# Moving the shift, split, softmax-sum and token-norm steps of a six-stage decoder kernel from VectorE to TensorE and ScalarE, under new issue orders

## The chip, the cores and the metric

The kernel runs on one core of one Trainium2 chip. The metric is the device time of one execution in microseconds (us). Three runs of the kernel before took 1211.38, 1211.68 and 1213.33 us; the median is 1211.68 us.

## What is computed

The input is 32 sequences of 128 tokens with 128 channels, and a second set of the same shape, the context. Six layers follow one another, each with a residual sum and a layer norm behind it (float32 throughout):

```python
x = ln(x + mamba(x))                 # conv of 4 taps, SiLU, a scan over 128 steps with 16 states, gate
x = ln(x + window_attention(x, ctx)) # 16 heads of 8 channels, a window of 16 keys, softmax
x = ln(x + experts(x))               # 8 experts with the top 2 weighted, and a shared one
x = ln(x + self_attention(x))        # one causal head
x = ln(x + cross_attention(x, ctx))  # masked keys, softmax, then a merge product
x = ln(x + quantised_ffn(x))         # two products of rounded rows and ternary weights, GELU between
```

## The kernel before, in words

The 32 sequences are worked in 8 groups of NB = 4, so that a tile is 128 x 512 (T = 512). Each engine has one generator per stage, and each `yield` ends a step of it. The stages are `front_layer` (convolution, the B and C rows of the scan, the step sizes), `scan_layer` (16 states, each a decay on ScalarE, a drive, a scan and a read on VectorE, a sum on GpSimd), `gates_layer`, `keys_layer`, `window_layer` (window attention, and the gating of the experts at its end), `experts_layer` (experts and self-attention) and `cross_layer` (cross-attention and the feed-forward network).

Stages of different groups run side by side: while group g is in cross, group g+1 is in experts, g+2 in window and keys, g+3 in the scan and gates, g+4 in the front. The order in which one engine issues the steps of all these stages is written out by hand in tables: `FILL_SLOTS` for the first four rounds, `SLOTS` for the round with all stages (once, then a loop of three, then once without a front), `DRAIN_SLOTS` for the last three rounds, which have no scan. A number in a table is the place of a step in the engine's order. `together` merges the steps by these places. An engine does its instructions strictly in that order, and engines meet only at semaphores. `scan_layer` of VectorE ends with `start_group(g + 1)` (the copy `bc_split` at line 1343), so a round lasts from one such copy to the next.

The steps that the change touches:
- Softmax of the window (line 1412: maximum on VectorE; line 1414: the subtraction of the maximum, from the PSUM bank into `probs`; line 1071: the exponential on ScalarE, in place). This happens 8 times in a group, for 4 sequences and 2 halves of the heads.
- Softmax of self-attention (lines 1313 and 1315 in `shift`, 1131 exponential, 1321 to 1325 in `weigh`) and of cross-attention (1313, 1315, 1148, 1543, 1545).
- Splits of a float32 tile into three bfloat16 parts, which an exact product with 0/1 rows needs. For B and C in the front: line 977 rounds, 1331, 1334 and 1337 take the rests on VectorE, 989 and 991 copy them on ScalarE. For the weights of the experts: 1463, 1091, 1467, 1470, 1473, 1094, 1097.
- Norms over the channels of a token, `token_norm` (line 1517), twice in `cross_layer`, four instructions each.
- The table of functions of ScalarE is loaded by line 929 (`table`), and by the compiler where a function needs another one (the 25 loads at line 1019).

A float32 product of 512 columns on TensorE stands in the trace as two instructions (x2); a transpose or a bfloat16 product is one.

```python
for u in range(2):                                   # VectorE, window_layer
    heads = slice(u * PAIRS, (u + 1) * PAIRS)
    s = win_ps[u][:].rearrange("p (h k) -> p h k", k=KW)
    dve.tensor_reduce(top[:, heads], s, X, ALU.max).then_inc(sem("xs_top"), 1)
    dve.wait_ge(sem("xs_top"), g * (2 * NB) + 2 * b + u + 1)
    dve.tensor_tensor(probs[:, heads], s, top[:, heads].unsqueeze(2).broadcast_to([P, PAIRS, KW]),
                      ALU.subtract).then_inc(sem("xs_shift"), 1)
```

## Time and profile before

| | us |
|---|---|
| profiled execution, its own time | 1211.52 |
| its span, first to last instruction | 1209.8 |
| VectorE (DVE) busy | 1043.8 |
| TensorE (PE) busy | 869.4 |
| ScalarE (ACT) busy | 795.3 |
| GpSimd (POOL) busy | 571.7 |
| mean granted TensorE clock, share of 2.4 GHz | 0.836 |

Busy time is the time in which at least one instruction of the engine was under way, so that instructions that overlap at their ends are not counted twice there. A group of instructions, on the other hand, is given with the sum and the mean of its single durations. Shares over the whole span mix eleven rounds with different limits, so rounds have to be read one at a time. The granted clock is either 1.0 (2.4 GHz) or 0.5 (1.2 GHz) at a moment; a mean lies between.

### The profile page before, as it was taken

Reading aid. Unit: us, or ns where it says so; the run is one execution under the profiler, and the core shown is the slowest. Engines: PE = TensorE matmul, PEld = TensorE weight load, DVE = VectorE, ACT = ScalarE, POOL = GpSimd, SP = SyncE. Lnnn points to the kernel's source line nnn. Section 1 sums busy time; section 2 is a strip of 40 time slices with the busy share of each in tenths; the row PEclk is TensorE's granted clock in tenths of the full one; section 3 lists DMA queues with packets and bytes.
Section 4 is the critical chain, followed back from the end, with each engine's and each line's share of the span. In section 5 each row is a group of like instructions: output and inputs, shape, how many; then the busy total and the mean of one; then the engine's idle time right before and its main releaser. Section 6 shows DMA issues by size and latency. Waiting matters only on the chain. (4 is left out here: it accounts for less than half of the span.)

```text
span 1209.8 us, 15823 instructions
## 1 busy us (share of the span) xinstructions
PE 869.4 (72%) x5653; PEld 421.4 (35%) x5662; DVE 1043.8 (86%) x1505; ACT 795.3 (66%) x1165; POOL 571.7 (47%) x207
## 2 busy tenths in 40 slices
PE   6362786489748975898668974898577875987752
PEld 2120242134324432353334433443333333544331
DVE  4999898979998999899998999899998999476644
ACT  2553564387748775787758884887767674786733
POOL 4389584667454645365355636366336526200000
PEclk9575797589969996799869996899779686998975
DMA  6000000000000000000000000000000000000000
GB/s 166 1 9 0 9 10 1 9 9 2 1 0 20 1 1 0 27 12 1 1 26 11 0 0 0 26 11 0 0 18 12 1 1 9 12 1 9 12 9 9
DMA packets 29289, 13.56 MB, mean 11 GB/s; under 512 B 7512, under 2 KB 28848, under 8 KB 29232
## 3 DMA queue, kind: packets, MB, share of 16 engines
q1 hardware_dynamic: 17600, 8.77, 2.6%
q10 hardware_dynamic: 11632, 4.04, 1.3%
q8 instruction: 34, 0.56, 0.2%
q14 instruction: 23, 0.19, 0.1%
HBM read 10.71 MB, written 2.10 MB: 11 GB/s over the span
## 5 line engine op out<-in xcount | busy, mean ns | idle before, releaser
L512 POOL TENSOR_TENSOR y_sum<-y_sum,read 128x1024 f32<-128x1024 f32 x128 | 476.3, 3721 | 347.9 <-DVE read L1378 346.1
L1365 DVE TENSOR_TENSOR_SCAN state<-decay,drive 128x1024 f32<-128x1024 f32 x128 | 295.0, 2304 | 2.9 <-ACT decay L1019 1.3
L1019 ACT ACTIVATE decay<-delta,a_neg 128x1016 f32<-128x1016 f32 x128 | 144.4, 1137 | 55.5 <-DVE state L1365 43.3
L1354 DVE TENSOR_TENSOR drive<-du,b_ps 128x1024 f32<-128x1024 f32 x128 | 155.5, 1215 | 10.8 <-PE b_ps L625 8.6
L929 ACT ACT_TABLE_LOAD x118 | 151.4, 1283 | 12.4 <-issue 10.3
L1378 DVE TENSOR_TENSOR read<-state,c_ps 128x1024 f32<-128x1024 f32 x128 | 155.2, 1212 | 0.3
L521 POOL TENSOR_TENSOR k_heads<-kT,head_mask 128x1280 f32<-128x1280 f32 x32 | 82.5, 2577 | 143.3 <-PE win_ps L693 92.7
L628 PE MATMUL c_ps<-bc_split,sel 96*128 96x512 bf16 x128 | 59.4, 464 | 112.8 <-DVE read L1378 112.7
L628 PEld LDWEIGHTS c_ps<-bc_split,sel 96*128 96x128 bf16 x128 | 13.1, 102 | 172.2 <-DVE read L1378 147.1
L625 PE MATMUL b_ps<-bc_split,sel 96*128 96x512 bf16 x128 | 58.6, 458 | 18.4 <-DVE bc_split L1343 13.5
L693 PE MATMUL win_ps<-k_heads,qT 64*32 64x512 f32 x512 | 68.9, 608 | 0.0
L585 PE MATMUL last_ps<-xT,w_conv 128*128 128x512 f32 x128 | 61.0, 627 | 6.4 <-ACT xT L965 6.4
L1412 DVE TENSOR_REDUCE top<-win_ps 128x8 f32<-128x512 f32 x64 | 43.5, 680 | 14.3 <-PE win_ps L693 14.0
L800 PE MATMUL two_ps<-x,w_up 128*128 128x512 f32 x96 | 52.6, 630 | 2.1 <-DVE ak L1481 2.1
L1109 ACT ACTIVATE aq<-two_ps,up_col 128x512 f32<-128x512 f32 x56 | 38.5, 688 | 22.5 <-PE two_ps L800 20.6
L1481 DVE TENSOR_TENSOR ak<-aq,two_ps 128x512 f32<-128x512 f32 x48 | 32.6, 679 | 20.8 <-PE two_ps L805 20.8
L1071 ACT ACTIVATE probs<-probs 128x512 f32<-128x512 f32 x64 | 38.0, 626 | 14.6 <-DVE probs L1414 14.2
L1414 DVE TENSOR_TENSOR probs<-win_ps,top 128x512 f32<-128x512 f32 x64 | 44.3, 692 | 2.2
L702 PE MATMUL win_ps<-ident,probs 128*128 128x128 f32 x256 | 38.6, 292 | 8.5 <-ACT probs L1071 8.3
L684 PE MATMUL win_ps<-wt_xv,ctxT 128*64 128x128 f32 x512 | 44.1, 295 | 0.0
L802 PE MATMUL two_ps<-ak,w_down 128*128 128x512 f32 x84 | 43.8, 603 | 0.0
L1075 ACT ACTIVATE pT<-win_ps 128x512 f32<-128x512 f32 x64 | 35.8, 595 | 9.0 <-PE win_ps L702 8.9
(334 smaller groups left out, 1817.8 us busy)
## 6 DMA issues: line engine op xcount, KB each, us to landing
x_in<-in_x SPq DMA_DIRECT2D x8, 256.0 KB, 2.9
ctx_win<-in_ctx SPq DMA_DIRECT2D x8, 256.0 KB, 2.8
out_x<-out_tok SPq DMA_DIRECT2D x8, 256.0 KB, 2.2
ctx_tok<-in_ctx ACTq DMA_DIRECT2D x7, 256.0 KB, 2.9
last_tiles<-in_L_attn_conv_w SPq DMA_DIRECT2D x1, 512.0 KB, 5.0
last_tiles<-in_L_ffn_w ACTq DMA_DIRECT2D x2, 256.0 KB
w_down<-in_L_ffn_down_w ACTq DMA_DIRECT2D x1, 512.0 KB
w_up<-in_L_ffn_up_w SPq DMA_DIRECT2D x1, 512.0 KB, 6.5
```

What stands on the lines that cost most here:

```text
L512: pool.tensor_tensor(y_sum[:], y_sum[:], read[:, n % 2], ALU.add).then_inc(sem("y_sum"), 1)
L521: pool.tensor_tensor(k_heads[:], kT[:, b].unsqueeze(1).broadcast_to([P, PAIRS, PAD + L]), head_mask[:].unsqueeze(2).broadcast_to([P, PAIRS ...
L585: mm = pe.matmul(bank[:], w_conv[:, k, h * P:(h + 1) * P], xT[:, :, k:k + L], start=(k == 0), stop=(k == TAPS - 1))
L625: pe.matmul(b_ps[:], sel[:, n], bc_split[:], start=True, stop=True).then_inc(sem("b_ps"), 1)
L628: pe.matmul(c_ps[:], sel[:, NS + n], bc_split[:], start=True, stop=True).then_inc(sem("c_ps"), 1)
L693: mm = pe.matmul(win_ps[u][QB * c:QB * c + QB, :], qT[rows_u, b * L + QB * c:b * L + QB * c + QB], k_heads[rows_u, :, QB * c:QB * c + KW], ...
L800: pe.matmul(two_ps[1][:], w_up[:, i - 1], x2[:], start=True, stop=True).then_inc(sem("up_ps"), 1)
L929: act.preload_act_table_set(name)
L1019: act.activation(decay[:, n % 2, :, 1:], delta[:].rearrange("p h (b t) -> p (h b) t", b=NB)[:, :, 1:], ACT.Exp, scale=a_neg[:, n:n + 1]).t ...
L1354: dve.tensor_tensor(drive[:], du[:], b_ps[:].unsqueeze(1).broadcast_to(both), ALU.mult).then_inc(sem("drive"), 1)
L1365: dve.tensor_tensor_scan(state[:, n % 2].rearrange("p h t -> p (h t)"), decay[:, n % 2].rearrange("p s t -> p (s t)"), drive[:].rearrange( ...
L1378: dve.tensor_tensor(read[:, n % 2], state[:, n % 2], c_ps[:].unsqueeze(1).broadcast_to(both), ALU.mult).then_inc(sem("read"), 1)
```

## The change

The subtraction of the maximum in the window becomes a product on TensorE: the maximum is negated as it is reduced, and the identity times the broadcast maximum is added onto the scores in PSUM (`lower`); ScalarE's exponential then reads PSUM. In self- and cross-attention the maximum goes into the exponential as a bias, and the exponential adds up its own row sum, one instruction for each of the 4 sequences. The two splits are taken off VectorE: in the front TensorE subtracts the rounded part in PSUM with a constant of -1 blocks (`less_b`), and ScalarE copies; in the gating the split is made before the transposes, on 128 x 32 values. Both token norms go to ScalarE as scale and bias. All three order tables are written anew for TensorE, ScalarE, VectorE and, but for the drain, GpSimd. In the layers of the last group alone, `keep_clock` issues products of constants, whose result is not used, ahead of TensorE's waits: 4, 8, 6, 2 and 4 of them at five places behind the experts in `experts_layer`; and in `cross_layer` 5 ahead of the scores, 10 ahead of the transposes of the weights, 2 ahead of the weighted sum, 18 ahead of the transposes of `ri`, 4 ahead of the first product of the feed-forward network, 22 ahead of the transposes of its activations, and 3 in each of the four steps of its second product. `front_layer` of VectorE is gone, and `start_group(0)` moves into `prep_layer`. The exponential of cross-attention is changed like that of self-attention, and the norm that gives `out_tok` like that of `x5`; the diff shows one of each.

```diff
@@ TensorE
+            def keep_clock(bank, count):
+                for _ in range(count):
+                    pe.matmul(bank[:], ident_b[:], band_b[:].unsqueeze(1).broadcast_to([P, PAIRS, KW]), start=True, stop=True)
...
@@ TensorE, front_layer
+                for part, (name, src) in enumerate((("bc_hi", bc_next), ("bc_mid", bc_mid))):
+                    yield
+                    pe.wait_ge(sem(name), g + 1)
+                    pe.matmul(last_ps[0][0:SPLIT, :], less_b[:, part], src[:], start=False, stop=True, skip_group_check=True
+                              ).then_inc(sem("bc_rest"), 1)
...
-                        pe.wait_ge(sem("bc_rest"), g * 3 + 1)
+                        pe.wait_ge(sem("bc_next"), g + 1)
...
@@ TensorE, window_layer
+                def lower(b, u):
+                    pe.wait_ge(sem("xs_top"), g * (2 * NB) + 2 * b + u + 1)
+                    pe.matmul(win_ps[u][:], ident[:], top[:, u * PAIRS:(u + 1) * PAIRS].unsqueeze(2).broadcast_to([P, PAIRS, KW]),
+                              start=False, stop=True, skip_group_check=True).then_inc(sem("xs_shift"), 1)
...
                 for b in range(NB):
-                    mm = pe.transpose(win_ps[1][0:SPLIT, b * L:(b + 1) * L], comb3[:, b].rearrange("p r e -> p (r e)"),
-                                      ident[:])
+                    pe.transpose(win_ps[0][0:EXPERTS, b * L:(b + 1) * L], lg[:, b], ident[:])
+                for b in range(NB):
+                    mm = pe.transpose(win_psb[1][0:SPLIT, b * L:(b + 1) * L], comb3[:, b].rearrange("p r e -> p (r e)"),
+                                      ident_b[:])
...
@@ TensorE, cross_layer
+                if last:
+                    keep_clock(win_ps[0], 18)
                 pe.wait_ge(sem("ri"), g + 1)
...
@@ ScalarE, front_layer
+                act.wait_ge(sem("bc_rest"), g * 2 + 1)
+                act.activation(bc_next[32:64, :], last_ps[0][32:64, :], ACT.Copy)
+                act.activation(bc_mid[64:96, :], last_ps[0][64:96, :], ACT.Copy).then_inc(sem("bc_mid"), 1)
+                yield
+                act.wait_ge(sem("bc_rest"), g * 2 + 2)
+                act.activation(bc_next[64:96, :], last_ps[0][64:96, :], ACT.Copy).then_inc(sem("bc_next"), 1)
...
@@ ScalarE, window_layer
-                        act.activation(p, p, ACT.Exp, scale=float(HD) ** -0.5).then_inc(sem("probs"), 1)
+                        act.activation(probs[:, u * PAIRS:(u + 1) * PAIRS], win_ps[u][:].rearrange("p (h k) -> p h k", k=KW),
+                                       ACT.Exp, scale=float(HD) ** -0.5).then_inc(sem("probs"), 1)
...
-                act.activation(comb_split[32:64, :], comb_rest1[32:64, :], ACT.Copy)
...
-                act.activation(comb_split[64:96, :], comb_rest2[64:96, :], ACT.Copy).then_inc(sem("comb_split"), 1)
...
@@ ScalarE, experts_layer
-                act.activation(self_w[:], self_w[:], ACT.Exp, scale=float(D) ** -0.5).then_inc(sem("self_exp"), 1)
+                for b in range(NB):
+                    mm = act.activation(self_w[:, b], two_ps[1][:, b * L:(b + 1) * L], ACT.Exp, scale=float(D) ** -0.5,
+                                        bias=self_top[:, b:b + 1], accum_out=self_sum[:, b:b + 1])
+                mm.then_inc(sem("self_exp"), 1)
...
@@ ScalarE, cross_layer
+                act.wait_ge(sem("ss1"), g + 1)
+                for b in range(NB):
+                    mm = act.activation(x5[:, b], last_ps[0][:, b * D:(b + 1) * D], ACT.Identity, scale=rs[:, b:b + 1],
+                                        bias=token_off[:, b:b + 1])
+                mm.then_inc(sem("x5"), 1)
...
@@ VectorE, shift and weigh
-                dve.tensor_tensor(dst, src, top[:].unsqueeze(2).broadcast_to([P, NB, L]), ALU.subtract
-                                  ).then_inc(sem(name + "_shift"), 1)
+                if scale == 1.0:
+                    dve.tensor_reduce(top[:], src, X, ALU.max, negate=True).then_inc(sem(name + "_shift"), 1)
+                else:
+                    dve.tensor_reduce(top[:], src, X, ALU.max).then_inc(sem(name + "_step"), 1)
+                    dve.wait_ge(sem(name + "_step"), steps + 1)
+                    dve.tensor_scalar(top[:], top[:], -scale, None, ALU.mult).then_inc(sem(name + "_shift"), 1)
...
-                dve.tensor_reduce(total[:], w, X, ALU.add).then_inc(sem(name + "_step"), 1)
...
@@ VectorE, window_layer
-                        dve.tensor_tensor(probs[:, heads], s, top[:, heads].unsqueeze(2).broadcast_to([P, PAIRS, KW]),
-                                          ALU.subtract).then_inc(sem("xs_shift"), 1)
+                        dve.tensor_reduce(top[:, heads], s, X, ALU.max, negate=True).then_inc(sem("xs_top"), 1)
...
-                dve.tensor_tensor(comb_rest1, win_ps[1][0:SPLIT, :], comb_split[:], ALU.subtract).then_inc(sem("comb_rest"), 1)
...
-                dve.tensor_copy(comb_mid, comb_rest1).then_inc(sem("comb_rest"), 1)
...
-                dve.tensor_tensor(comb_rest2, comb_rest1, comb_mid, ALU.subtract).then_inc(sem("comb_rest"), 1)
+                dve.tensor_copy(comb3[:, :, 0, 0:EXPERTS], lg[:]).then_inc(sem("gating"), 1)
+                dve.tensor_tensor(score[:], lg[:], comb3[:, :, 0, 0:EXPERTS], ALU.subtract).then_inc(sem("gating"), 1)
+                dve.tensor_copy(comb3[:, :, 1, 0:EXPERTS], score[:]).then_inc(sem("gating"), 1)
+                dve.tensor_tensor(comb3[:, :, 2, 0:EXPERTS], score[:], comb3[:, :, 1, 0:EXPERTS], ALU.subtract
+                                  ).then_inc(sem("comb3"), 1)
...
@@ VectorE, cross_layer
-                token_norm(1, x5, by_batch(last_ps[0][:]), "x5")
+                dve.scalar_tensor_tensor(token_off[:], mv[:, :, 0], -1.0, rs[:], ALU.mult, ALU.mult).then_inc(sem("ss1"), 1)
...
-                token_norm(2, out_tok, merged, "out_tok")
+                dve.scalar_tensor_tensor(token_off[:], mv[:, :, 0], -1.0, rs[:], ALU.mult, ALU.mult).then_inc(sem("token_off"), 1)
```

## Rows read from the trace of the kernel before

**Rows 1.** The page's first part: busy time of each engine over the span.

```profile
PE 869.4 (72%) x5653; PEld 421.4 (35%) x5662; DVE 1043.8 (86%) x1505; ACT 795.3 (66%) x1165; POOL 571.7 (47%) x207
```

**Rows 2.** Busy time in windows, one round each: PE, PEld, DVE, ACT, POOL, clock.

```profile
36.40:118.60 82.20, 37.08 (x70) 11.89 (x70) 80.27 (x69) 39.18 (x41) 63.24 (x15) 0.62 0.01 3
118.60:231.70 113.10, 74.15 (x538) 31.37 (x538) 101.73 (x102) 57.86 (x79) 73.94 (x22) 0.74 0.02 5
231.70:354.30 122.60, 94.13 (x623) 42.10 (x624) 110.54 (x118) 83.38 (x109) 73.64 (x21) 0.86 0.02 5
...
622.70:755.80 133.10, 102.17 (x705) 50.76 (x705) 125.94 (x182) 97.88 (x144) 67.55 (x20) 0.88 0.03 8
...
889.00:1026.60 137.60, 102.45 (x682) 51.39 (x683) 125.57 (x180) 91.99 (x135) 67.64 (x20) 0.79 0.03 9
1026.60:1110.30 83.70, 73.59 (x630) 38.85 (x631) 52.72 (x127) 63.76 (x107) 9.30 (x4) 0.95 0.03 8
1110.30:1161.80 51.50, 40.17 (x166) 21.08 (x165) 30.14 (x80) 37.45 (x63) 0.00 (x0) 0.93 0.05 12
1161.80:1209.80 48.00, 17.19 (x76) 12.46 (x77) 20.37 (x64) 16.37 (x35) 0.00 (x0) 0.57 0.02 6
```

**Rows 3.** Waits in one round of the loop, 622.7 to 755.8 us.

```profile
DVE ak L1481 <- PE two_ps L805: 3.1, 3, 1.4
...
PE c_ps L628 <- DVE read L1378: 9.3, 3, 3.6
```

**Rows 4.** VectorE's groups by shape, whole run: count, busy us, mean ns, idle before.

```profile
L1414 DVE TENSOR_TENSOR probs<-win_ps,top 128x512 f32<-128x512 f32 x64 | 44.3, 692 | 2.2
...
L1315 DVE TENSOR_TENSOR self_w<-two_ps,self_top 128x512 f32<-128x512 f32 x8 | 5.5, 691 | 0.3
...
L1467 DVE TENSOR_TENSOR attT<-win_ps,comb_split 96x512 f32<-96x512 f32 x8 | 5.3, 669 | 0.0
...
L1334 DVE CAST bc_mid<-resid_scan 96x512 bf16<-96x512 f32 x8 | 3.7, 464 | 0.0
...
L1453 DVE SCALAR_TENSOR_TENSOR lg<-rank,score 128x32 f32<-128x32 f32 x8 | 1.5, 192 | 0.3
```

**Rows 5.** VectorE's timeline: start us, duration us, instruction.

```profile
919.34 0.69 DVE L1414 TENSOR_TENSOR probs<-win_ps,top 128x512 f32<-128x512 f32 x1
919.95 0.68 DVE L1412 TENSOR_REDUCE top<-win_ps 128x8 f32<-128x512 f32 x1
...
1177.30 1.36 DVE L1517 TENSOR_SCALAR last_tiles<-last_ps,mv,rs 128x128 f32<-128x128 f32 x4
```

**Rows 6.** Chain of waits, in order of time: start us, us, engine, tile, line.

```profile
1080.15 0.44 PE win_ps L742 x4
...
1112.30 0.86 PE b_ps L778 x2
...
1158.27 2.07 PE two_ps L534 x2
```

**Rows 7.** ScalarE's groups by shape, whole run.

```profile
L1148 ACT ACTIVATE last_tiles<-last_tiles 128x512 f32<-128x512 f32 x8 | 5.0, 623 | 2.5 <-DVE last_tiles L1315 2.5
...
L1156 ACT ACTIVATE last_tiles<-last_ps,cross_sum 128x128 f32<-128x128 f32 x32 | 9.1, 369 | 8.5 <-PE last_ps L873 8.4
...
L1198 ACT ACTIVATION_READ_ACCUMULATOR last_tiles<-last_tiles 128x1 f32 x32 | 6.0, 188 | 0.0
```

**Rows 8.** ScalarE's groups by shape, loop round 622.7 to 755.8 us: loads of function tables.

```profile
L929 ACT ACT_TABLE_LOAD x15 | 19.2, 1283 | 0.3
...
L1019 ACT ACT_TABLE_LOAD x3 | 3.8, 1283 | 0.1
```

**Rows 9.** TensorE's timeline in the last round, with its waits in brackets.

```profile
1169.16 2.07 PE L873 MATMUL last_ps<-ctx_tok,last_tiles 128*128 128x128 f32 x8 [0.69 <-ACT last_tiles L1151]
...
1181.75 1.11 PE L892 MATMUL last_ps<-ident,last_tiles 128*128 128x128 f32 x4 [6.68 <-DVE last_tiles L1563]
...
1195.61 0.61 PE L909 MATMUL last_ps<-w_t,hqT 128*128 128x128 bf16 x4 [0.78 <-ACT hqT L1206]
```

246 lines of the change are left out of this document (127 added, 119 removed).

## Prediction

> **What bounds the kernel now.** I read the page's first part, then the rounds one by one, then what VectorE waits for in one round, and last the chain of waits at the end, where VectorE is no longer full.
>
> On the page VectorE is busiest, with 1043.8 us of 1209.8 [rows 1]. The rounds say where this counts [rows 2]. In a round of the loop VectorE is busy for 125.9 of 133.1 us, TensorE for 102.2, ScalarE for 97.9 and GpSimd for 67.6; the other three rounds with all seven stages and the same VectorE work look alike. So VectorE lacks only 7.2 us of being the whole round, and the longest of its waits there are 3.1 us for products of the experts [rows 3]. TensorE meanwhile waits 9.3 us for reads of the scan [rows 3]: it is the follower. In the three rounds that fill the pipeline VectorE is busy for 80.3 of 82.2, 101.7 of 113.1 and 110.5 of 122.6 us; in the last round with a scan 125.6 of 137.6. In the three drain rounds this turns: VectorE 52.7 of 83.7 and TensorE 73.6; then 30.1 of 51.5; then 20.4 of 48.0, with the clock at 0.57 of full [rows 2]. There no engine is full but the first round's TensorE, and the chain of dependent steps sets the time.
>
> **VectorE, per group.** An instruction's duration overlaps the next one's: the subtraction of 0.69 us is followed 0.61 us later [rows 5]. So a removed instruction is worth its duration less 0.08 us, or at most its duration.
> - Window: 8 subtractions of 0.692 us [rows 4]: 4.9 to 5.5 us.
> - Front split: a subtraction (0.661), a cast (0.464, [rows 4]) and a subtraction (0.678): 1.6 to 1.8 us.
> - Gating split: 0.669 [rows 4] + 0.562 + 0.685: 1.7 to 1.9 us. Added are four small steps of some 0.19 us [rows 4] for one of 0.21; with the gap between dependent steps, 0.6 to 0.75 us.
> - Softmax of self and cross: two subtractions (0.691 [rows 4] and 0.692) and two sums (0.684 and 0.685), less one small step of 0.17: 2.3 to 2.6 us.
> - Token norms: a set of four takes 1.36 us [rows 5], the other 1.11: 2.3 to 2.5 us. Added: two small steps, 0.4 us.
>
> Low end 12.8 - 1.15 = 11.6 us, high end 14.3 - 1.0 = 13.3 us. I take 12.0, near the low end, because the spacing was read from the timeline itself. VectorE then has 114 us in a loop round.
>
> **TensorE, per group.** The lowering is a float32 product of 512 columns, a pair of instructions: 0.86 us where the clock is up, as the pair at 1112.30 us [rows 6]; eight make 6.9 us. The front's two small products and the gating's eight transposes for four add about 0.6 us, at the price of 0.44 us for four transposes [rows 6]. So 102.2 becomes 109.7 us. This is the price of the change, and in a round of 122 us it leaves TensorE 12 us of idle time where it had 31. What covers it is idle time that was spent waiting for VectorE; if that cover is gone, each of the 7.5 us is paid.
>
> **ScalarE, per group.** Two exponentials of 0.62 become four each. A piece of 128 columns costs 0.369 us by itself [rows 7], and four of them 1.14 us together; each accumulator read is 0.188 [rows 7], of which about half shows. So +0.9 us for each of the two. Two norms of four pieces add 2.6 us. The eight window exponentials read PSUM instead (+0.05 each). The front adds one copy (+0.5), the gating loses two (-1.26). Following the steps through the new tables, a loop round changes the function table 16 times where it did 18 times (15 and 3), at 1.283 us each [rows 8]: -2.6 us. Sum +1.4 us, so 99 us: no bound.
>
> The Trainium skill, "ScalarE: Activation LUTs", section "Rules for kernel authors", speaks against the norms' move: adds and multiplies belong on VectorE, which is faster per element. By its figures an ACTIVATE with two pointer operands over 128 elements is an estimate of 0.39 us start to start, which would make the two norms 3.1 us for the 2.6 above, and the round's sum +1.9 instead of +1.4. Neither changes the bound here, since the row of ScalarE has 35 us to spare in a round [rows 2].
>
> **Round by round.**
> - Start up to 36.4 us: the front's chain swaps VectorE hops for TensorE and ScalarE hops; 0, between -1 and +1.
> - First scan: only a front split: -1.6 us.
> - Second: window, front and gating, 7.7 us less on VectorE, but it has 11.4 us of waits that stay or grow: -6.5.
> - Third: the same and self-attention, 8.8 us less: -8.
> - The four rounds with everything: -12.0 on VectorE, +1 given back. The wait that grows is the one for the experts' products [rows 3], since TensorE has 7.5 us more to do in a shorter round. -11 each, **-44**.
> - Last scan, no front: 10.4 us less: -9.5.
> - First drain round: TensorE is busy for 73.6 of 83.7 us [rows 2], so here the eight lowerings count. Between +6.9 (all paid) and -2.6 (all hidden, and two table loads fewer in ScalarE's order): **+3**, about the middle.
> - Second drain round: the last group's normalisation and projections run slowly. A product pair takes 2.07 us there and 0.86 us elsewhere [rows 6]; the constant products can bring two or three such steps to the short price: -2.5, between +2 and -4.
> - Last round: in the chain the four-fold transposes and products take 2.07, 1.11 and 0.61 us [rows 9] where the fast forms elsewhere took 0.89, 0.44 and 0.40. With the others alike and the four steps of the last product (0.62 each) this is 5.9 us. Against it the exponential in pieces (+0.9, less 0.7 for the subtraction), and the norms' hop to ScalarE (+0.4 and +0.5), rounded up for the semaphores: net **-4**.
>
> The sum is -1.6 - 6.5 - 8 - 44 - 9.5 + 3 - 2.5 - 4 = -73.1 us. Against the profiled execution's own 1211.5 (its span and 1.7 us around it; the median of the runs is 1211.7, so nothing needs adjusting) this gives **1138 us**.
>
> **Rivals.**
> 1. *VectorE stays as well fed as it is.* If its idle time does not grow, the loop gives 12 each and the other scan rounds 1.6 + 7.7 + 8.8 + 10.4, together -76.5; the drain costs nothing and the last rounds bring 8. About 1127 us; with rows at the high end of 13.3 us, another 5 to 6 us, 1121. For it: idle of 7 us among 180 instructions shows how well one order can do [rows 2]. Against it: three engines near 100 us or above are harder to pack than one.
> 2. *TensorE becomes a second bound.* Its waits for ScalarE are not VectorE's doing; if some 15 us of its 31 us stay, a round is 109.7 + 15 = 125 us, -8 each. With the other rounds cut likewise (-1.6, -4, -6, -7), the drain at +6 and the end at -4, the sum is -49: 1163 us. For it: 77% busy before the addition. Against it: part of its busy time is products on the slow clock, which a fuller round would shorten.
> 3. *The lowering blocks TensorE's queue* (slower). `lower` waits on the maximum in the middle of TensorE's strict order, and behind it stand the spreads of B and C for the scan, so each wait of it reaches VectorE's scan again. If all of TensorE's 31 us of waits stay, a full round is 102.2 + 31 + 7.5 = 140.6 us: five such rounds +37, the drain +7.5, the end -7: about 1249 us. It turns into a loss from the point at which TensorE's remaining waits pass 133 - 109.7 = 23.4 us in a round. Against it: the 9.3 us for reads [rows 3] follow VectorE and must shrink with it.
> 4. *The constant products hold the chain up instead.* at the lower clock one takes about 0.43 us: 18 take 7.7 us in a wait of 6.68, and three take 1.3 us in one of 0.78 [rows 9]. Summed, the end is 5 to 7 us longer, not 4 shorter: 1148 us. The Trainium skill, "TensorE: Matmul & The Clock Gate", section "What's actually happening", says that activity releases the throttle, so these products would raise the clock; the slow rows behind TensorE's waits [rows 9] agree as far as they go, but none shows filler in a wait.
>
> That the change does not do what it says (the removed steps return elsewhere on VectorE) is excluded by the diff, but all relief could be lost in a worse order: then about 1211 us.
>
> **How the numbers follow.** My forecast, with the variant of rival 4 inside it (1124 to 1152): 0.45. Rival 1, 1105 to 1124: 0.20. Rival 2, 1152 to 1185: 0.25. Relief all lost, or little left of it: 0.03 for no change, 0.01 just short of it. Rival 3 or another loss: 0.06. A measurement of this kernel can tell about 0.2% from no change, 2.4 us. So faster 0.91, same 0.03, slower 0.06. The range from 1109 to 1170 takes in most of rival 1 (0.17), the forecast and most of rival 2 (0.18): 0.80.
>
> **What would show it.** Right: rounds of 121 to 123 us between two `bc_split` copies, VectorE at 113 to 115 us busy in each, TensorE near 110, ScalarE near 99 with 16 table loads; a first drain round no more than 7 us longer; in the last round, transposes of `ri` in 0.44 and not 1.11 us. Wrong: VectorE waiting over 12 us in a round, for products behind a `lower` (rivals 2 and 3); a last round of 50 us with constant products running when a wait ends (rival 4).

## The result and the profile after

| | before | after |
|---|---|---|
| median of 20 runs each, us | 1211.88 (1209.39 to 1213.33) | 1216.97 (1211.98 to 1225.84) |
| profiled execution, us | 1211.5 | 1214.26 |
| its span, us | 1209.8 | 1212.5 |

The ratio is 1.006, with a 95% interval of 1.0043 to 1.0078: slightly slower, where 1138 us had been forecast. The changed kernel's 20 runs fall into two halves, ten of 1212.0 to 1215.1 us (mean granted clock 0.857 to 0.862) and ten of 1218.8 to 1225.8 us (0.850 to 0.860), so its median lies between them, and the profile is of a run of the faster half. The page's first part, after, beside [rows 1]:

```profile
PE 945.4 (78%) x5935; PEld 458.6 (38%) x5935; DVE 962.3 (79%) x1348; ACT 813.1 (67%) x1321; POOL 567.7 (47%) x208
```

VectorE lost 81.5 us of work and TensorE gained 76. Both engines are now at 78 to 79%, and the kernel is no shorter. Where the time stands is seen by round (from one `bc_split` copy to the next; the last line is everything behind the last scan). The columns are those of [rows 2]:

```profile
32.59:116.75 84.16, 35.84 (x72) 11.72 (x72) 78.36 (x66) 42.83 (x46) 63.19 (x15) 0.64 0.01 3
116.75:221.01 104.26, 73.93 (x560) 32.05 (x560) 95.07 (x91) 58.22 (x79) 73.85 (x21) 0.83 0.02 6
221.01:340.27 119.26, 98.96 (x644) 45.08 (x644) 105.29 (x107) 82.24 (x113) 72.44 (x22) 0.89 0.02 5
...
613.78:749.56 135.78, 112.90 (x727) 56.38 (x727) 116.33 (x162) 99.78 (x163) 66.57 (x20) 0.88 0.03 9
...
886.64:1026.81 140.17, 111.95 (x719) 56.09 (x720) 118.90 (x168) 97.86 (x161) 66.62 (x20) 0.83 0.03 9
1026.81:1212.50 185.69, 150.75 (x975) 78.69 (x973) 81.88 (x233) 122.09 (x252) 9.29 (x4) 0.93 0.03 9
```

Against the same cuts of the kernel before (first copy at 36.37; rounds of 82.22, 113.09, 122.63; 134.62, 133.81, 133.09, 133.12 for the four rounds with everything; 137.70; 183.15):

| part | forecast, us | measured, us |
|---|---|---|
| start | 0 | -3.8 |
| first scan | -1.6 | +1.9 |
| second | -6.5 | -8.8 |
| third | -8 | -3.4 |
| four rounds with everything | -44 | +11.7 |
| last scan | -9.5 | +2.5 |
| drain and last round | -3.5 | +2.5 |
| sum | -73.1 | +2.7 |

Two of the rounds that fill the pipeline took the relief (12.2 us together); the four rounds with all stages gave nearly as much back (11.7). In one of them VectorE is busy for 116.3 us, where it was 125.9 [rows 2], and idle for 19.5, where it was 7.2. What it waits for there (engine, tile, releaser: us in total, times, longest), beside [rows 3]:

```profile
DVE ak L1525 <- PE two_ps L823: 5.0, 4, 2.6
DVE top L1462 <- PE win_ps L699: 2.9, 5, 1.0
DVE y_sum L1438 <- issue: 1.8, 1, 1.8
DVE self_top L1379 <- PE two_ps L849: 1.3, 1, 1.3
DVE token_off L1630 <- ACT rs L1214: 1.2, 2, 0.6
...
PE c_ps L634 <- DVE read L1428: 5.2, 2, 2.8
...
PE win_ps L706 <- DVE top L1462: 0.3, 1, 0.3
```

The reader is to see many small waits, none over 2.6 us, most of them for products of TensorE or for ScalarE; and that TensorE loses only 0.3 us in front of a lowering (L706). The group of the eight lowerings (busy us, mean ns, idle before):

```profile
L706 PE MATMUL win_ps<-top,ident 128*128 128x512 f32 x16 | 8.1, 606 | 0.3 <-DVE top L1462 0.3
```

The chain of waits shows why VectorE waits. From 660.2 to 693.6 us it runs through TensorE alone (start, us, tile and line):

```profile
660.20 1.12 PE win_ps L706 x2
661.33 3.58 PE last_ps L586 x8
...
677.39 0.86 PE win_ps L706 x2
...
679.97 0.86 PE win_ps L706 x2
...
692.60 0.99 PE win_ps L699 x8
```

and in the window of that stretch TensorE has no idle time at the upper clock (1.00 is 2.4 GHz), while VectorE is busy for 28.55 of 33.40 us:

```profile
660.20:693.60 33.40, 33.40 (x272) 14.95 (x273) 28.55 (x35) 24.34 (x37) 21.64 (x6) 1.00 0.00 0
```

The round's mean had hidden this. TensorE was idle for 31 us of a round before, but not there. In the kernel before the same stretch of the round was full on both engines, TensorE 33.78 and VectorE 34.25 us of 35.20:

```profile
667.30:702.50 35.20, 33.78 (x276) 14.94 (x275) 34.25 (x46) 27.05 (x37) 23.55 (x7) 1.00 0.00 0
702.50:755.80 53.30, 28.70 (x186) 16.39 (x184) 51.80 (x83) 34.61 (x57) 26.09 (x7) 0.77 0.00 0
```

Of TensorE's 31 us of idle time 24.6 lie behind that stretch, in the last 53 us of the round (the second line), where only the last batch's two lowerings of eight fall.

The chain goes on through the rest of the changed kernel's round. Added up over the whole round of 135.8 us it runs for 75.5 us on TensorE, 28.9 on ScalarE and 18.9 on VectorE; for 11.3 us the engine waited for nothing that the profile shows. Behind the full stretch it passes through the projections of self-attention, the maximum of its scores on VectorE, the four steps of the feed-forward network's second product, and then the spread of C (`c_ps`), which stands behind those steps in TensorE's order, to the scan's last steps:

```profile
716.98 2.07 PE two_ps L837 x2
719.05 1.71 PE two_ps L838 x2
...
723.82 0.70 DVE self_top L1379
...
733.69 0.61 PE last_ps L950 x4
734.29 0.43 PE c_ps L634
...
737.54 2.21 DVE state L1415
```

The projections run there on the lower clock (mean granted clock 0.51 from 717.0 to 722.4 us; 2.07 us for a pair of a size that takes 0.86 in the stretch). VectorE's twelfth scan of the round starts 93.5 us after the round's start, where it started after 94.4; the thirteenth starts after 113.3, where it started after 106.9. In the new order it stands behind the maximum of self-attention's scores, in the old order ahead of it. This is read from one chain, and no run here moves that step.

### The profile page after: what moved, and what is told of

Read it like the earlier page. It is cut to its first block, busy times and chain, and to the rows that moved or that the text cites. A ratio compares the mean times of both kernels' runs of the same rounds, so it can differ in the third digit from the quotient of the medians.

```text
span 1212.5 us, 16349 instructions
## 1 busy us (share of the span) xinstructions
PE 945.4 (78%) x5935; PEld 458.6 (38%) x5935; DVE 962.3 (79%) x1348; ACT 813.1 (67%) x1321; POOL 567.7 (47%) x208
## 4 chain that ended last, share of the span: by engine, by line
PE 46%; ACT 17%; DVE 13%; issue 5%; ACTq 0%; DVEq 0%
ACT L970 4%; PE win_ps L699 3%; PE last_ps L586 3%; PE two_ps L818 3%; DVE read L1428 3%; DVE state L1415 3%; PE win_ps L690 2%; PE win_ps L706 2%; ACT decay L1064 2%; PE two_ps L820 2%; ACT hqT L1254 2%; PE last_ps L957 2%; PE win_ps L713 1%; PE c_ps L634 1%; PE last_ps L950 1%
## 5 line engine op out<-in xcount | busy, mean ns | idle before, releaser
L509 POOL TENSOR_TENSOR y_sum<-y_sum,read 128x1024 f32<-128x1024 f32 x128 | 471.1, 3681 | 386.1 <-DVE read L1428 379.0
L1415 DVE TENSOR_TENSOR_SCAN state<-decay,drive 128x1024 f32<-128x1024 f32 x128 | 303.3, 2369 | 4.5 <-ACT decay L1064 3.2
L970 ACT ACT_TABLE_LOAD x106 | 136.0, 1283 | 12.0 <-issue 10.1
L706 PE MATMUL win_ps<-top,ident 128*128 128x512 f32 x128 | 63.8, 609 | 2.1 <-DVE top L1462 2.1
L1148 ACT ACTIVATE aq<-two_ps,up_col 128x512 f32<-128x512 f32 x56 | 38.4, 687 | 23.7 <-PE two_ps L818 21.6
L1115 ACT ACTIVATE probs<-win_ps 128x512 f32<-128x512 f32 x64 | 37.3, 596 | 25.2 <-PE win_ps L706 24.2
```

Of the source, the lines that this page charges most:

```text
L509: pool.tensor_tensor(y_sum[:], y_sum[:], read[:, n % 2], ALU.add).then_inc(sem("y_sum"), 1)
L706: pe.matmul(win_ps[u][:], ident[:], top[:, u * PAIRS:(u + 1) * PAIRS].unsqueeze(2).broadcast_to([P, PAIRS, KW]), start=False, stop=True, s ...
L970: act.preload_act_table_set(name)
L1415: dve.tensor_tensor_scan(state[:, n % 2].rearrange("p h t -> p (h t)"), decay[:, n % 2].rearrange("p s t -> p (s t)"), drive[:].rearrange( ...
```

## Experiments

Median, ratio to the kernel before with its 95% interval, the four rounds with everything, and of the third of them busy time of VectorE and TensorE and granted clock. For the kernel before the row is 1211.88; 134.6, 133.8, 133.1, 133.1; 125.9, 102.2, 0.88. For the changed kernel 1216.97; 136.8, 136.8, 135.8, 137.1; 116.3, 112.9, 0.88.

| run | us | ratio | rounds, us | VectorE | TensorE | clock |
|---|---|---|---|---|---|---|
| e1_shift_on_vector | 1255.7 | 1.033 to 1.038 | 139.7 137.1 139.6 139.9 | 122.9 | 110.7 | 0.84 |
| e2_lower_in_bf16 | 1228.9 | 1.008 to 1.020 | 139.1 133.1 137.1 136.2 | 116.3 | 110.1 | 0.86 |
| e3_no_constants | 1220.9 | 1.007 to 1.013 | 136.7 136.8 136.7 135.5 | 116.8 | 113.5 | 0.86 |
| e4_old_order | 1319.0 | 1.085 to 1.091 | 150.4 150.1 150.4 153.3 | 117.3 | 112.2 | 0.89 |
| f1_before_no_shift | 1204.0 | 0.992 to 0.996 | 134.4 133.6 133.4 133.3 | 123.5 | 103.5 | 0.88 |
| f2_before_lowering | 1270.4 | 1.045 to 1.051 | 147.2 143.8 143.5 146.4 | 123.6 | 111.8 | 0.88 |
| f3_constants_in_tail | 1224.2 | 1.009 to 1.013 | 136.8 136.9 137.1 138.7 | 115.8 | 116.8 | 0.90 |
| f4_constants_bf16_lower | 1226.6 | 1.012 to 1.015 | 137.2 136.3 136.4 136.5 | 117.6 | 115.2 | 0.89 |
| g1_before_one_tap | 1222.5 | 1.006 to 1.011 | 136.9 138.6 136.9 136.7 | 126.5 | 104.3 | 0.84 |
| g5_before_one_tap_no_shift | 1215.3 | 1.001 to 1.004 | 136.9 137.0 138.2 136.5 | 123.8 | 104.3 | 0.83 |
| g3_after_no_shift | 1239.2 | 1.016 to 1.025 | 139.6 137.0 139.8 139.9 | 116.5 | 111.1 | 0.84 |
| g4_tail_relief | 1252.6 | 1.033 to 1.036 | 137.3 140.4 140.0 140.0 | 123.1 | 103.9 | 0.88 |
| h1_one_tap_constants | 1221.3 | 1.007 to 1.011 | 137.3 136.7 136.6 136.6 | 126.6 | 103.8 | 0.85 |
| h5_one_tap_no_shift_constants | 1214.2 | 1.003 to 1.005 | 136.3 136.3 136.5 136.5 | 123.7 | 105.4 | 0.84 |
| h2_after_no_shift_constants | 1234.5 | 1.019 to 1.025 | 140.1 136.7 136.6 136.5 | 116.5 | 109.4 | 0.87 |
| h4_tail_relief_early_free | 1232.3 | 1.017 to 1.021 | 137.4 136.8 136.5 136.5 | 123.1 | 102.3 | 0.90 |
| i1_before_less_vector | 1198.3 | 0.987 to 0.991 | 135.9 133.0 132.8 134.6 | 119.9 | 105.8 | 0.87 |
| h3_before_end_constants | 1205.0 | 0.994 to 0.997 | 135.8 133.7 133.5 133.6 | 125.8 | 103.4 | 0.88 |

The theories carry the names that the expectations gave them as they came up; each expectation says what its theory expects. In e1, e2, e4, f2, g1, g4 and h4 none of the times that were expected came true.

### The changed kernel, one part undone

**The subtraction back on VectorE**, no lowering, everything else as changed:

```
-    lower(b, u): pe.matmul(win_ps[u][:], ident[:], top[...], start=False, ...)
+    dve.tensor_tensor(probs[:, heads], s, top[...], ALU.subtract)
```

> The changed kernel with the window's subtraction back on VectorE and no lowering product; everything else, the new order too, as changed. Theory 1 (TensorE is full in the window's stretch of each round, and the eight lowerings of 0.86 us lengthen just that stretch): VectorE gets 5 us more per round, TensorE 7 us less, and a loop round falls from 136.5 to 127-130 us; the time is 1165-1185 us. Theory 2 (the new order itself is what costs): rounds stay at 134-140 us, the time 1205-1225 us, since VectorE has more to do in the same order.

It came out 3.6% above the kernel before, and above the changed kernel. TensorE's busy time of the third full round fell by 2.2 us although 8.1 us of lowering were gone, and the second round went from 104.3 to 119.6 us, with a clock of 0.69 where it had been 0.83. So the lowering is not simply a price that can be handed back.

**The lowering's operands in bf16** (one instruction each for two; the exponentials are shifted by a rounded maximum):

```
-        top = sb("top", [P, HEADS])          pe.matmul(win_ps[u][:], ident[:], top...
+        top = sb("top", [P, HEADS], BF16)    pe.matmul(win_ps[u][:], ident_b[:], top...
```

> The changed kernel with the negated maximum rounded to bfloat16 as it is written, so that the lowering is one bfloat16 product (about 0.22 us start to start) and not a float32 pair (0.86); a shift that is the same for a whole row cancels in the softmax. Theory 1: 5 us less per round on TensorE in its full stretch, a loop round of 129-132 us, the time 1170-1190 us. Theory 2: rounds move by 1 us or less, the time 1210-1220 us.

Rounds of 133.1 to 139.1 us, no shorter on the whole, the kernel 1.4% slower than before; the second round again 116.9 us at 0.69. Less TensorE work did not help here either, at a clock that was lower again (0.86 in the third full round for 0.88).

**No constant products:** `for _ in range(count)` in `keep_clock` becomes `range(0)`.

> The changed kernel without the constant products in the last group. If they hold the chain up more than the clock gives back: the last two rounds, 50.0 and 52.5 us, get shorter by 3-6 us together, the time 1208-1214 us. If they do what they can: the end is 3-8 us longer, 1220-1226 us. Both theories of the loop expect its rounds unchanged at 136-137 us.

The rounds stayed, and all behind the last scan took 191.4 us for 185.7: the constants are worth 5.7 us by these two profiles (the medians of the runs differ by 3.9). TensorE in the last round, without them (start, us, instruction, in brackets the wait):

```profile
1186.96 1.11 PE L927 MATMUL last_ps<-ident,last_tiles 128*128 128x128 f32 x4 [7.01 <-DVE last_tiles L1605]
...
1203.04 0.61 PE L950 MATMUL last_ps<-w_t,hqT 128*128 128x128 bf16 x4 [0.78 <-ACT hqT L1254]
1203.44 1.06 PE L957 MATMUL last_ps<-ident,last_tiles 128*128 128x128 f32 x4
```

and with them, in the changed kernel:

```profile
1177.02 4.05 PE L532 MATMUL win_ps<-band_b,ident_b 128*128 128x512 bf16 x18
1184.20 1.12 PE L927 MATMUL last_ps<-ident,last_tiles 128*128 128x128 f32 x4 [3.14 <-DVE last_tiles L1605]
...
1201.19 0.40 PE L950 MATMUL last_ps<-w_t,hqT 128*128 128x128 bf16 x4
1201.43 0.61 PE L957 MATMUL last_ps<-ident,last_tiles 128*128 128x128 f32 x4
```

The three constants in each short wait bring the last product's steps from 0.61 and 1.06 to 0.40 and 0.61 us. The 18 in the long wait end 3.14 us too early in this run: the transposes behind it are as slow with them, 1.12 us at a granted clock of 0.50, as without, 1.11. That does not make them useless. In the kernel before with the same constants (the last run below) they end 2.79 us ahead of the wait's end, and the transposes take 0.66 us at a clock of 1.00:

```profile
1171.97 4.05 PE L535 MATMUL win_ps<-band_b,ident_b 128*128 128x512 bf16 x18
1178.81 0.66 PE L914 MATMUL last_ps<-ident,last_tiles 128*128 128x128 f32 x4 [2.79 <-DVE last_tiles L1591]
```

**The old order** under the changed work (the three tables of before, with places added for the new steps):

```
-    FILL_SLOTS, SLOTS, DRAIN_SLOTS as changed
+    as before; the steps that are new stand between their old neighbours
```

> All parts of the change, lowering and constants too, but the steps issued in the order of the kernel before; added steps stand between the old neighbours (the lowerings between the scores and the transposes, the front's small products behind the B and C product, the x5 step ahead of the convolution's SiLU). Theory 1: the order matters little, since TensorE is full in the stretch of the window under either, 1205-1240 us with rounds of 135-140. Theory 2: without the new order the relief of VectorE shows, rounds of 125-131 us, 1160-1195 us.

1319 us, 8.8% slower. The new places were set by hand, so this says that the change needed a new order, and not how much of the result the order is.

### The kernel before, with work taken out

**No subtraction of the window's maximum** (the exponential reads the raw scores; the shift is left out):

```
-    dve.tensor_reduce(top...).then_inc(sem("xs_top"), 1); dve.tensor_tensor(probs..., ALU.subtract)
+    dve.tensor_reduce(top...).then_inc(sem("xs_shift"), 1)
```

> The kernel before, in its own order, with the window's subtraction left out altogether (the exponential reads the unshifted scores from PSUM; the softmax is the same but for overflow): 5 us less per round on VectorE, nothing added anywhere. Theory A (VectorE bounds a round of the kernel before, as the prediction said): a loop round falls from 133.1 to 128-129 us, the time to 1175-1185 us. Theory B (rounds are as long as TensorE's queue and clock make them, and VectorE is busy because it is given that time): rounds stay within 1.5 us, the time is 1203-1215 us.

5.5 us less on VectorE, nothing added anywhere, and the four rounds with everything are where they were. The gain of some 7 us is in the rounds with fewer stages (113.1 to 109.8 in the second, 137.7 to 135.3 in the last scan).

**The same subtraction replaced by the lowering, in the order of before:** `lower(b, 0)` and `lower(b, 1)` between `score` and `turn`.

> The kernel before, in its own order, with the subtraction as a product on TensorE, between the scores and the transposes. Theory A: TensorE has 31 us to spare in a round, so nearly all of VectorE's relief shows, 1180-1195 us. Theory B: the product lands in the stretch in which TensorE is full, rounds get 3-8 us longer, 1225-1260 us.

143.5 to 147.2 us a round. In the old order, at places set by hand, the lowering costs 10 to 13 us of a round, more than its own 8.1.

**One of the convolution's four taps,** TensorE's work in the full stretch:

```
-    for k in range(TAPS): mm = pe.matmul(bank[:], w_conv[:, k, ...], ..., stop=(k == TAPS - 1))
+    for k in range(1):    mm = pe.matmul(bank[:], w_conv[:, k, ...], ..., stop=True)
```

> The kernel before with one of the front convolution's four taps: six of its eight products of a round are left out, so its output is another. They stand in a row in the stretch of the round where TensorE has no idle time: 5.3 of its 7.0 us go (profile before: x16 in 7.03 us). Theory B (TensorE alone paces that stretch): a loop round falls from 133.4 to 128 to 129 us, the kernel by 30 us or more. Theory D (TensorE and VectorE both fill it, 32.6 and 33.6 us of 34, and share the pace): below 2 us of a round, VectorE's waits there stay below 2 us. Theory A (VectorE alone paces it): nothing, the same as D here; the run without the subtraction already speaks against A.

All theories missed: the round got some 3.6 us longer. A round cut into slices of ten microseconds shows where TensorE lost time. Before, in the fifth to seventh slice:

```profile
662.70:672.70 10.00, 10.00 (x38) 3.67 (x38) 9.66 (x14) 8.56 (x12) 5.55 (x3) 1.00 0.00 0
672.70:682.70 10.00, 9.97 (x120) 4.51 (x118) 9.97 (x11) 9.65 (x14) 5.07 (x2) 1.00 0.00 0
682.70:692.70 10.00, 8.71 (x97) 4.02 (x89) 9.90 (x13) 7.74 (x12) 8.82 (x3) 1.00 0.00 0
```

with one tap, in the fifth and sixth:

```profile
669.50:679.50 10.00, 7.56 (x40) 2.52 (x36) 8.98 (x14) 7.98 (x11) 5.50 (x3) 1.00 0.00 0
679.50:689.50 10.00, 7.45 (x95) 4.92 (x96) 8.99 (x10) 8.04 (x12) 5.89 (x2) 0.66 0.00 0
```

TensorE, with less to do, idles for 2.4 us of the fifth slice; in the next the clock has fallen (0.66 is a mix of 1.2 and 2.4 GHz), and its remaining products there take longer. So TensorE's busy time of this round is 104.3 us for 102.2, with 5.3 us of products gone, and VectorE's idle time 10.4 for 7.2.

**Both cuts together:**

> The kernel before with both cuts: one tap of the convolution and no subtraction of the row maximum (the exponential reads the raw scores); its output is another. TensorE loses 5.3 us and VectorE 5.5 us of a round in the same stretch. Theory D (both engines share the pace there): a loop round falls by 4 to 5.5 us, to 128 to 129.5, while each cut alone gives below 2. Theory B: the same as the one tap alone. If both cuts together give nothing, neither engine's amount of work paces that stretch, and the chain from scores to attended values through four engines does (theory C).

136.5 to 138.2 us: the same as one tap alone. Theory D, that the two engines share the pace and must be relieved together, finds no support here. But the clock dipped in this run too (0.54 in the sixth slice), so that it would also fail with the clock held up is not shown.

**Some ten microseconds of VectorE's work out, nothing put in its place** (left out: the window's subtractions, subtraction and sum of both softmaxes, the three steps that split the gate's weights):

```
-    dve.tensor_tensor(dst, src, top..., ALU.subtract)      (window, self, cross)
-    dve.tensor_reduce(total[:], w, X, ALU.add)             (self, cross)
-    comb_rest1, comb_mid, comb_rest2: subtract, cast, subtract
```

> The kernel before with VectorE work left out and nothing put in its place: the window's 8 subtractions, the subtraction and the sum of both softmaxes, and the three steps that split the gate's weights (ScalarE copies other data there); some 9 us of VectorE's 126 in a round, none on TensorE or ScalarE, and the output is another. The prediction's premise (VectorE's work sets the round): a loop round of 124 to 126, the kernel near 1150. Theory C (a chain through four engines sets it, with VectorE's queue only one link): 131 to 134, and VectorE's idle time grows by 6 us or more. Theory F (rounds settle only at certain lengths): the last two loop rounds within 0.3 us of 133.1, or of one step of 3.4 us below it, 129.7, and not between.

This is most of the prediction's relief without its prices: by the rows' durations 5.5 + 2.8 + 1.9 = 10.2 us of a round. The rounds are 132.8 to 135.9 us. VectorE's waits in the third:

```profile
DVE ak L1434 <- PE two_ps L775: 4.1, 3, 2.2
DVE stats L1459 <- PE last_ps L853: 2.0, 1, 2.0
DVE drive L1319 <- PE b_ps L595: 1.8, 4, 1.0
DVE out_tok L1470 <- ACT rs L1138: 1.2, 1, 1.2
```

Its idle time rose from 7.2 to 12.9 us; its busy time fell by 6.0 and not 10, in large part because its scans and one more step now take longer (16 scans 36.7 us before, 39.1 now; the last step of the front's split 0.7 and 1.6):

```profile
L1330 DVE TENSOR_TENSOR_SCAN state<-decay,drive 128x1024 f32<-128x1024 f32 x16 | 39.1, 2446 | 0.9 <-issue 0.8
...
L1302 DVE TENSOR_TENSOR squares_scan<-resid_scan,bc_mid 96x512 f32<-96x512 f32 x1 | 1.6, 1600 | 0.0
```

So VectorE's work does not set these rounds. VectorE's four normalisations of the window's attended values, counted from the round's start, came about a microsecond later and not earlier: 38.4, 56.4, 69.8 and 85.1 us before, 39.4, 57.2, 70.8 and 86.1 now. The kernel's gain of 12 us lies again in the other rounds: 113.1 to 105.8 in the second, 122.6 to 119.7 in the third, 137.7 to 134.2 in the last scan. Theory F, that rounds come only at certain lengths, missed too in its strict form: 134.6 is none of them.

### Is it the clock that gives the relief back?

**Constants ahead of the waits for the scan's last reads** (8 each in rounds with a cross layer, 4 in each step of the second round), in the changed kernel and with the bf16 lowering:

```
+    if beside_cross and n >= NS - 3: keep_clock(last_ps[1], 8)
+    if second: keep_clock(two_ps[0], 4)
     pe.wait_ge(sem("read"), g * NS + n + 1)
```

> The changed kernel with more constant products: 8 ahead of each of the last three waits for a read of the scan in the rounds with cross, and 4 ahead of each such wait in the round that brings the first window. Theory 3 (TensorE's clock falls in the idle end of a round, and the first 10-15 us of the next run at half speed): a loop round falls by 4-8 us to 128-132, the mean clock rises from 0.87 to 0.92 or more, the time is 1175-1195 us. If the clock isn't what counts: rounds within 1.5 us of 136.5, or longer by the products themselves, 1212-1230 us.

> The same constants, with the lowering in bfloat16 (5 us less on TensorE per round). Theory 3: the bfloat16 form lost 14 us only because TensorE's clock fell with the work; with the clock held, it is faster than the float32 form with constants by 1-4 us per round, 1160-1185 us. If the order is what counts: it stays slower than the float32 form, 1215-1235 us.

The clock of a round rose to 0.89 or 0.90, and the rounds stayed at 136.3 to 138.7. With the bf16 lowering the second round is 108.1 us at a clock of 0.86, where it was 116.9 at 0.69. With the float32 lowering the same constants made it longer, 110.0 us for 104.3, at 0.86 for 0.83; so the clock alone does not set that round either. In the full rounds the faster clock at these places brings nothing. It did not reach the projections of self-attention, which stand ahead of them in the chain: their first pair still took 2.08 us. What the upper clock there would give was not tried.

**The changed kernel without any shift:**

```
-    pe.matmul(win_ps[u][:], ident[:], top[...], start=False, ...)      (lower)
```

> The changed kernel with no shift at all: neither the lowering on TensorE nor a subtraction, so the exponential reads the raw scores; its output is another. TensorE loses the 8.1 us of the lowering of a round, VectorE keeps its 116. Theory B: a loop round falls from 136.6 to 130 or less, since TensorE's queue there is 8 us shorter. Theory D: to 131 to 133, VectorE's idle time of 20 us falls by 3 to 5. If it stays above 135, the lowering is not what lengthened the round, and the new order of the work is.

8.1 us of TensorE's work gone, and the rounds at 137.0 to 139.9 us, above the 135 that its expectation set as the mark, but at a lower clock (0.84 for 0.88), so this run alone does not clear the lowering. Then **the same with two constants ahead of each score bank** (3.5 us for 8.1):

```
+    keep_clock(win_ps[u], 2)
     pe.matmul(win_ps[u][:], ident_b[:], band_b[:]..., start=True, ...)
```

> The changed kernel with no shift at all and two constant bf16 products ahead of each of the 8 score banks (16 in a round, 3.5 us) in place of the lowering (8.1 us); the output is another. Theory E: granted clock 1.00 from the 10th to the 80th us of a round, and a loop round falls from 139.8 without constants to 131 to 134, below the changed kernel's 136.6. Theory C: 135 to 137. If the round stays at 139 although the clock is back, the clock was not what lengthened it.

The sixth slice of a round, without shift:

```profile
689.60:699.60 10.00, 10.00 (x56) 4.66 (x56) 8.32 (x7) 4.14 (x6) 6.55 (x2) 0.77 0.00 0
```

and with the constants:

```profile
683.50:693.50 10.00, 10.00 (x107) 5.26 (x107) 9.79 (x11) 4.45 (x8) 7.72 (x3) 1.00 0.00 0
```

The clock is back, and three of the four rounds are at 136.5 to 136.7, where they were 137.0 to 139.9. So part of what less work costs is the clock: up to 3 us of a round. But with 4.6 us less TensorE work than the changed kernel by price (3.5 by busy time) at nearly the same clock (0.87), the round is the changed kernel's own 136.6 (the mean of its four). Neither the lowering nor TensorE's amount of work sets it.

**One tap with constants, without and with the subtraction:** `keep_clock(bank, 4)` ahead of each remaining product of the convolution.

> The kernel before with one of four taps, as in the run with one tap, and in its rounds with a cross layer 8 constant bf16 products (1.8 us at 0.22 us each) ahead of the two remaining products, so TensorE has 3.5 us less than before and 1.8 us more than with one tap alone; the output is another. Theory E (the clock gives the relief back): the slice that stood at 0.66 with one tap alone is at 1.00 again, and a loop round falls from 136.9 to 130 to 132. Theory C (the chain of hand-overs sets the length): the clock may hold, but the round comes out at 133 to 134, as before. If the clock falls as without constants: 136 to 138, and nothing is told.

> The same without the subtraction too: VectorE has 5.5 us less, TensorE 3.5 us less than before in the same stretch, the output is another. Theories D and E together (both engines share the pace, and the clock hid it): a loop round of 128 to 130, and 3 us or more below the run with one tap and constants. Theory C, where the chain is a subtraction shorter for each head group but nothing else: 131 to 133. If it stays at 133 or above with the clock at 1.00 from the 10th to the 80th us of a round, neither engine's amount of work paces that stretch.

The clock's dip stayed, 0.66 in the sixth slice, so the first tells nothing of theory E, as its expectation said for this case. The second had the same dip, so theory D is not settled by it either. The two kernels' rounds of 136.5 us, with 2.9 us of VectorE's busy time between them, show once more that VectorE's work is not what counts.

### The relief in the last third, and the end

**Only the parts that relieve VectorE there,** in the order of before (softmax shifts and sums, the gate's split and the output norm as changed, and the constants at the end):

```
+    act.activation(self_w[:, b], two_ps[1][...], ACT.Exp, bias=self_top[...], accum_out=self_sum[...])   (and cross)
+    act.activation(out_tok[:, b], merged[:, b], ACT.Identity, scale=rs[...], bias=token_off[...])
-    comb_rest1, comb_mid, comb_rest2 on VectorE
```

> The kernel before, in its own order, with only those parts of the change that relieve VectorE in the last third of a round or after the front: both softmaxes' shifts and sums on ScalarE, the gate split made ahead of the transposes, the output norm on ScalarE, and the constant products in the last group's layers. The lowering, the front split and the first token norm stay as before. VectorE loses about 5 us of a round, TensorE gains below 2. Theories B and D (the last third is paced by VectorE's scan): a loop round falls by 2 to 4 us, the last round by 5 to 6, the kernel to 1185 to 1198. If the last third is paced by the chain of the layers beside the scan: loop rounds within 1 us, and only the end's 5 to 6 us: 1204 to 1208.

1252.6 us. A round begins with a new wait at the head of TensorE's queue, ahead of the projections and spreads for the scan:

```profile
PE last_ps L840 <- ACT out_tok L1216: 3.2, 1, 3.2
```

The scan's second step comes 13.6 us after the round's start, where it came after 8.5. **With that wait's cause taken away:**

```
-    pe.wait_ge(sem("out_tok"), g)
+    pe.wait_ge(sem("merged6"), g)
```

> The run with the relief in the last third, with one edit: TensorE's first wait of a round is for the last product's reader (merged) in place of the output norm, which only ScalarE's and VectorE's own order then has to follow. There the wait was 3.2 us at the head of TensorE's queue, and the second scan step of a round came 5 us later than in the kernel before (13.6 for 8.5 us from the round's start). If that wait gave the relief back: the second step again at 8.5 to 10, a loop round of 131 to 135, the kernel 1195 to 1215. If the round stays at 138 or above, the added norm on ScalarE or the new softmax there lengthens it by itself.

The second step comes after 10.1 us and the settled rounds fell from 140.0 to 136.5: the output norm on ScalarE had cost 3.5 us of a round through that one wait. The other 3.4 us above the kernel before stay with the parts that were moved, and were not taken apart. The changed kernel does not pay this price: in its third full round, in its own order, TensorE has no wait for `out_tok`.

**The kernel before with the constants at its end, and nothing else:**

> The kernel before with the change's constant bf16 products in the last group's layers and nothing else. Rounds up to the last scan are those of the kernel before (loop 133.1). The changed kernel's end was 5.7 us shorter with constants than without (185.7 for 191.4): the same here gives 1204 to 1207, a ratio of 0.994 to 0.997. If the constants there only made up for the change's own longer handovers at the end, the gain is below 2 us.

1205.0 us, a ratio of 0.995 (0.994 to 0.997); behind the last scan it takes 176.8 us for 183.2. Nothing is left out in it, and it is faster than both kernels.

## Why the prediction was wrong, by its steps

- **What bounds the kernel** is the step that failed: "So VectorE lacks only 7.2 us of being the whole round". It was read from a share of busy time. Taking 10 us off VectorE with nothing added left the full rounds at 132.8 to 135.9 us. A full engine in a strict order can be a follower all the same. The chain of waits of the kernel before did not reach into these rounds (its pieces cover 16% of the span), and the busy share took its place without a test.
- **The Trainium skill**, "Perfetto Trace Analysis", section "Identifying the Most-Contended Engine", has the engine with the highest occupancy optimised first, and for VectorE takes occupancy as a fair measure of how near it is to its roofline. Here it agrees for the second round (105.8 for 113.1 us with VectorE relieved) and differs for the full rounds, where VectorE was at 94.6% of the round and its relief bought nothing. The measurement decides.
- **VectorE's -12.0** was 9.6 us of busy time (125.9 to 116.3). The size was nearly right; "+1 given back" was wrong: its idle time rose by 12.3.
- **TensorE's +7.5** was 10.7. The lowering alone is 8.1 us where 6.9 were taken. "What covers it is idle time that was spent waiting for VectorE" did not hold: most of that idle time is at the round's end, and four of the eight lowerings stand in the stretch without any, or right ahead of it. Yet taking them out again (without shift, with constants) changed nothing, so this is not the cause of the loss by itself.
- **ScalarE's +1.4** was 1.9 (97.9 to 99.8), no bound, as said.
- **The full rounds' -44** came as +11.7: the failed step, four times over. The last scan's -9.5 came as +2.5; there VectorE's relief alone did give 3.5 us (137.7 to 134.2), and the change as a whole took it back. **The filling rounds' -6.5 and -8** came as -8.8 and -3.4: there VectorE's relief does show. The first scan's -1.6 came as +1.9, and the start's 0 as -3.8.
- **The end:** the constants' share of the terms, 2.5 us and the 5.9 inside the net -4, stands against 5.7 us measured with and without them, and 6.3 in the kernel before: the sign was right, the size too large. The rest behind the last scan, taken as +4.9 (+3 and 1.9 inside the -4), is +8.2 (185.7 less 183.2, and the 5.7 that the constants took off). Cut at VectorE's last residual sum of a group (`resid_two`: 1105.5 and 1156.8 us before, 1105.2 and 1160.9 after), the first drain round came 0.5 us shorter for +3, the second 4.4 longer for -2.5, the last 1.4 shorter for -4. The second drain round thus went the other way.
- **The rivals:** the loss came near the point that rival 3 had named, 23.4 us of remaining waits of TensorE in a round (22.9 measured), but not by its mechanism: in front of a lowering TensorE waits for 0.3 us. Rival 2, TensorE as a second bound, was right that TensorE is full in the stretch and too mild by 11 us of a round; and taking TensorE's work out again did not shorten the round. Rival 4 did not happen: the 18 and the 22 constants ended ahead of their waits' ends, and the steps with three got shorter.
- **"VectorE waiting over 12 us in a round"** named the right sign of trouble, but for one cause. It waits for 19.5 us behind many.

What stays open: which of the hand-overs sets a full round. Relief on VectorE alone (5.5 and 10 us) left the rounds of the kernel before as they were, with the clock at 0.87 to 0.88, and relief on TensorE alone left those of the changed kernel, at 0.87. So neither engine's amount of work by itself sets them. Relief on both together was only run with the clock's dip, and so is not settled. The changed kernel's chain passes through three engines in turn, and it puts the thirteenth scan behind self-attention; that the new order there is what adds the 3 us of a round over the kernel before is argued from that chain and not tried. For the kernel before there is no such chain to compare with. Nor was it taken apart what each of the change's moves to ScalarE adds.

## What to carry to other kernels

Before an engine is called the bound, leave out some of its work without putting it elsewhere, and look round by round: an engine that is busy for 95% of a stage can still be the follower. A busy share is an average of the stage; look for the stretch where the engine that gets the work has no idle time, and for which engine stands at the head of a strict queue. Work can also be too little: a gap in TensorE's stream was paid for with a slower clock on what follows.

## What the runs showed of the hardware

- **Less work on TensorE made it slower.** With 5.3 us of products left out, the clock in a slice of ten microseconds fell from 1.00 to 0.66, and TensorE's busy time in the round rose by 2.1 us.
- **Lengths of full rounds crowd together in part.** In 12 of the 20 kernels the last two full rounds are within 0.3 us of each other, at 133.1 to 133.6, 136.4 to 136.9 or 139.6 to 140.0 us, although the work differs. In the other eight they are not (135.8 and 137.1 in the changed kernel, 137.1 and 138.7 in f3). What holds them where they agree was not tried.
- **GpSimd and VectorE hold each other up.** With VectorE relieved, a scan that starts while GpSimd adds up `y_sum` takes 3.2 us and not 2.28. VectorE's and GpSimd's timelines of that kernel:

```profile
658.24 2.28 DVE L1330 TENSOR_TENSOR_SCAN state<-decay,drive 128x1024 f32<-128x1024 f32 x1
663.88 3.23 DVE L1330 TENSOR_TENSOR_SCAN state<-decay,drive 128x1024 f32<-128x1024 f32 x1
...
696.76 2.28 DVE L1330 TENSOR_TENSOR_SCAN state<-decay,drive 128x1024 f32<-128x1024 f32 x1
...
646.07 2.35 POOL L482 TENSOR_TENSOR y_sum<-y_sum,read 128x1024 f32<-128x1024 f32 x1
...
662.60 6.68 POOL L482 TENSOR_TENSOR y_sum<-y_sum,read 128x1024 f32<-128x1024 f32 x2
...
696.92 4.28 POOL L482 TENSOR_TENSOR y_sum<-y_sum,read 128x1024 f32<-128x1024 f32 x1 [4.58 <-DVE read L1343]
```

The addition takes 2.35 us by itself and 4.28 where it starts 0.16 us behind a scan, which is about the scan's rest and its own time. The Trainium skill, "SBUF — State Buffer", section "Summary: rules for kernel authors", says that of two such operations the second to issue is blocked until the first is done, where VectorE's has two inputs in SBUF and GpSimd's reads SBUF; these rows agree. So a recorded duration can hide a wait, and VectorE's busy time shrinks by less than the work that is taken out.
